# A Mamba scan loop rearranged: quarters of two channel blocks and two batches, C by DMA, input terms on ScalarE and TensorE

**Trace summary.** The page is one execution under the profiler, slowest core; times in us unless marked ns, Lnnn a source line. Parts: engine busy times, 40 slices in busy tenths (PEclk is TensorE's granted clock), DMA queues, the critical chain, the costliest instruction groups (busy, mean ns, idle before and its releaser), DMA issues.

```text
span 1305.8 us, 13270 instructions
## 1 busy us (share of the span) xinstructions
PE 1068.2 (82%) x4024; PEld 611.6 (47%) x4024; DVE 838.3 (64%) x1862; ACT 594.0 (45%) x1403; POOL 467.5 (36%) x705
## 2 busy tenths in 40 slices
PE   8768686878697799966899899889998999987661
PEld 3222222222454345743466656665656566745550
DVE  5389999999578512588566656665666566351225
ACT  4555555555064421133566456654655565221220
POOL 0046464656014420023234243414341522045771
PEclk9979889899887899987999999999999999978995
DMA  9700000000140000000000000000000000006553
GB/s 333 216 1 1 0 1 0 1 0 1 64 206 1 1 0 1 30 1 1 1 1 1 1 1 1 1 2 0 1 1 2 0 1 1 1 23 228 194 175 107
DMA packets 25317, 52.09 MB, mean 40 GB/s; under 512 B 2648, under 2 KB 20060, under 8 KB 24480
## 3 DMA queue, kind: packets, MB, share of 16 engines
q1 hardware_dynamic: 20512, 34.85, 7.8%
q0 software_dynamic: 4736, 16.40, 3.7%
HBM read 41.91 MB, written 17.59 MB: 46 GB/s over the span
## 4 chain that ended last, share of the span: by engine, by line
PE 36%; DVE 22%; ACT 11%; issue 6%; POOL 5%; DMA 1%; SPq 0%; DVEq 0%; POOLq 0%; ACTq 0%
PE psum L603 4%; PE psum L812 4%; PE psum L713 4%; DVE arena L1387 4%; PE psum L789 3%; PE psum L893 3%; PE psum L747 3%; DVE arena L1587 3%; PE psum L737 2%; ACT arena L1159 2%; PE psum L611 2%; ACT psum L999 2%; ACT arena L1016 2%; DVE arena L1598 2%; PE psum L802 2%
## 5 line engine op out<-in xcount | busy, mean ns | idle before, releaser
L1856 POOL TENSOR_TENSOR arena<-arena 128x1024 f32<-128x1024 f32 x64 | 150.9, 2358 | 175.7 <-DVE arena L1387 175.7
L1387 DVE TENSOR_TENSOR_SCAN arena<-psum,arena 128x1024 f32<-128x1024 f32 x64 | 146.6, 2290 | 12.4 <-ACT psum L999 7.4
L1587 DVE TENSOR_REDUCE arena<-psum 128x1 f32<-128x512 f32 x128 | 87.9, 687 | 96.5 <-PE psum L789 53.3
L1896 POOL TENSOR_TENSOR arena<-arena 128x512 f32<-128x512 f32 x48 | 52.8, 1099 | 261.6 <-DVE arena L1566 261.3
L497 PE MATMUL psum<-arena 128*128 128x512 f32 x256 | 134.4, 650 | 12.6 <-POOL arena L1856 12.6
L812 PE MATMUL psum<-arena 128*128 128x256 f32 x512 | 123.9, 384 | 5.6 <-ACT arena L1174 5.6
L789 PE MATMUL psum<-arena 128*128 128x512 f32 x256 | 123.0, 605 | 2.7 <-ACT arena L1133 2.7
L999 ACT ACTIVATE psum<-arena 128x1024 f32<-128x1024 f32 x64 | 71.6, 1118 | 111.0 <-DVE arena L1387 110.9
L812 PEld LDWEIGHTS psum<-arena 128*128 128x128 f32 x512 | 97.7, 192 | 46.1 <-issue 27.4
L1159 ACT ACTIVATE arena<-psum,arena 128x512 f32<-128x512 f32 x128 | 98.5, 781 | 5.6 <-DVE arena L1589 5.6
L1174 ACT ACTIVATE arena<-psum 128x512 f32<-128x512 f32 x128 | 73.5, 597 | 58.1 <-PE psum L802 57.3
(11 more groups left out here) (262 smaller groups left out, 2029.7 us busy)
## 6 DMA issues: line engine op xcount, KB each, us to landing
experts_of<-in_moe SPq DMA_DIRECT2D x3, 2048.0 KB, 24.4
arena<-in_attn SPq DMA_DIRECT2D x1, 5408.0 KB, 23.8
rows_of<-arena SPq DMA_DIRECT2D x1, 3983.5 KB, 32.6
arena<-in_ffn SPq DMA_DIRECT2D x1, 3136.0 KB, 10.3
arena<-in_in SPq DMA_DIRECT2D x4, 512.0 KB, 5.6
arena<-in_ctx SPq DMA_DIRECT2D x1, 2048.0 KB, 15.5
arena<-rows_to SPq DMA_DIRECT2D x8, 256.0 KB, 5.4
arena<-rows_of SPq DMA_DIRECT2D x1, 1285.0 KB, 14.9
```

Of the source, the lines that this page charges most:

```text
L1387: dve.tensor_tensor_scan(H[:, it % 2, :], bank(4, 2), DBU[:, it % 2, :], 0.0, ALU.mult, ALU.add)\
L1587: step(dve.tensor_reduce(nmax[:, g % 4:g % 4 + 1], bank(2 * (h % 2) + m), AX.X, ALU.max, negate=True))
L1856: pool.tensor_tensor(HC[:, it % 3, :], H[:, it % 2, :], CB[:, it % 2, :], ALU.mult)\
```

**Starting point.**

| | us |
|---|---|
| time, median of 3 runs | 1311.73 (1309.19 to 1313.2) |
| profiled execution: its own time | 1307.71 |
| profiled execution: span | 1305.8 |
| TensorE busy in the span | 1068.2 (82%) |
| VectorE busy | 838.3 (64%) |
| ScalarE busy | 594.0 (45%) |
| GpSimd busy | 467.5 (36%) |
| the 64 scans (L1387), VectorE | 146.6 |
| the 64 input terms (L1370), VectorE | 76.9 |
| first scan starts, last gating of y ends | 64.6, 332.3 |

**Reference program.**

```python
def _L0_attn_ref(x, W_in, conv_w, conv_b, W_x, W_dt, b_dt, A_log, D, W_out):
    xs, z = jnp.split(x @ W_in.T, 2, axis=-1)
    ...
    u = silu(conv)
    x_dbl = u @ W_x.T
    dt_r = x_dbl[..., :dt_rank]
    Bm = x_dbl[..., dt_rank:dt_rank + d_state]
    Cm = x_dbl[..., dt_rank + d_state:]
    dt = jax.nn.softplus(dt_r @ W_dt.T + b_dt)
    A = -jnp.exp(A_log)
    dA = jnp.exp(dt[..., None] * A)
    dBu = dt[..., None] * Bm[:, :, None, :] * u[..., None]

    def step(h, inp):
        dA_t, dBu_t, C_t = inp
        h = dA_t * h + dBu_t
        y = jnp.einsum('bds,bs->bd', h, C_t)
        return (h, y)
    ...
    y = (jnp.moveaxis(ys, 0, 1) + u * D) * silu(z)
    return y @ W_out.T
```

**Patch.** The loop again has 64 steps, but a step now takes a quarter: two of the four channel blocks and two of the four batches, side by side in 1024 columns. So a row of B or C has only 512 tokens and serves both blocks. The C rows are stored once to DRAM and come back by one DMA a step, spread over the partitions, into four buffers. In two of three steps the input term is made by ScalarE: dt u is turned once per quarter, so that tokens lie on the partitions, ScalarE multiplies each of four token tiles by B as a scale per partition, and eight TensorE transposes put the term into PSUM. In these steps the decay goes to SBUF. In every third step VectorE makes the term as before, with B from one bank read for both blocks. Decays are made in two halves. The sum over the states runs three steps behind. Softplus (`softplus`, `softplus_out`) and gating (`gate_y`) do per quarter what they did per block, on as many elements; their part of the diff is left out. The zeroing of the row buffers and the copies of the experts' weights in DRAM are issued after the loads of the next layers' weights.

```diff
@@ -118,13 +118,37 @@
 DT_BANKS = (4, 6, 0, 4)
+STEPS = NBLK * NS
+HALF = T // 2
+def on_act(it):
+    return it % 3 != 0
+def act_terms(it):
+    return len([i for i in range(it + 1) if on_act(i)])
+def dve_terms(it):
+    return it + 1 - act_terms(it)
+def quarter(buffer, k):
+    n, q = k // 2, k % 2
+    return buffer[:, 2 * q:2 * q + 2, n * HALF:(n + 1) * HALF]
@@ -215,17 +239,23 @@
...
         DTU = view(wb.take(NBLK * T)).rearrange("p (m t) -> p m t", m=NBLK)
-        DTR = view(wb.take(T))
+        DTR_ = wb.take(T)
+        DTR = view(DTR_)
+        BCF = view(wb.take(T))
         assert wb.at <= c_start
...
         loop = Region(c1.take(9 * T)[0])
-        DBU = view(loop.take(2 * T)).rearrange("p (i t) -> p i t", i=2)
+        DBU = view(loop.take(T))
         H = view(loop.take(2 * T)).rearrange("p (i t) -> p i t", i=2)
         HC = view(loop.take(3 * T)).rearrange("p (i t) -> p i t", i=3)
-        CB = view(loop.take(2 * T)).rearrange("p (i t) -> p i t", i=2)
+        CB = view(loop.take(2 * T)).rearrange("p (i t) -> p i t", i=4)
+        TB = [view(at).rearrange("p (t d) -> p t d", t=4) for at in (loop.take(T), DTR_)]
+        DA = view((c_start, 2 * T)).rearrange("p (i t) -> p i t", i=2)
+        DTUT = view(XT_).rearrange("p (i t d) -> p i t d", i=2, t=4)
+        BT = view((wb_start + 10 * T, NT * 2 * NS)).rearrange("p (t n) -> p t n", t=NT)
         SPZ = view((wa_start, NBLK * T)).rearrange("p (m t) -> p m t", m=NBLK)
...
@@ -350,6 +380,7 @@
...
         assert b6.at <= c_start
+        bc_rows = nc.dram_tensor("bc_rows", (2 * NS, T), F32, kind="Internal").ap()
         consts6 = Region(total)
...
@@ -365,6 +396,7 @@
...
         rows_in = [sem(f"rows_in{n}") for n in range(len(LOADS6))]
+        c_in = [sem(f"c_in{n}") for n in range(4)]
         w_in = [sem(f"w_in{n}") for n in range(WB6)]
...
@@ -388,6 +420,19 @@
...
             sp.dma_start(pos_i[:, :], dram["pos"]).then_inc(ld["pos"], 16)
+            sp.wait_ge(S["bc_copied"], 1)
+            sp.dma_start(bc_rows, BCF[0:2 * NS, :]).then_inc(S["bc_out"], 16)
+            sp.wait_ge(S["bc_out"], 16)
+            for it in range(STEPS):
+                n, st = it // (2 * NS), it % NS
+                if it >= 4:
+                    sp.wait_ge(S["hc_ready"], it - 3)
+                sp.dma_start(CB[:, it % 4, :], bc_rows[NS + st:NS + st + 1, n * HALF:(n + 1) * HALF].broadcast_to([P, HALF]))\
+                  .then_inc(c_in[it % 4], 16)
+            sp.wait_ge(S["x_added"], NT)
+            sp.dma_start(ffn_all, dram["ffn"]).then_inc(ld["ffn"], 16)
+            sp.dma_start(attn_all, dram["attn"]).then_inc(ld["attn"], 16)
             sp.wait_ge(S["const_ready"], 1)
...
@@ -395,10 +440,6 @@
...
                              dram["moe"][:, at:at + NE * KD * EF].rearrange("p (e c) -> p e c", e=NE)).then_inc(S["moved"], 16)
-            sp.wait_ge(S["x_added"], NT)
-            sp.dma_start(ffn_all, dram["ffn"]).then_inc(ld["ffn"], 16)
-            sp.dma_start(attn_all, dram["attn"]).then_inc(ld["attn"], 16)
             sp.wait_ge(S["x_added"], 3 * NT)
...
@@ -489,35 +530,64 @@
...
                 def sum_y(it):
-                    m, s = it // NS, it % NS
+                    k, st = it // NS, it % NS
                     pe.wait_ge(S["hc_ready"], it + 1)
-                    if s == 0 and m > 0:
-                        pe.wait_ge(S["y_used"], m)
-                    for n in range(2):
-                        mm = pe.matmul(bank(6 + n), ident, HC[:, it % 3, n * 512:(n + 1) * 512],
-                                       start=(s == 0), stop=(s == NS - 1))
+                    if st == 0 and k > 0:
+                        pe.wait_ge(S["y_used"], k)
+                    for j in range(2):
+                        mm = pe.matmul(bank(4 + j), ident, HC[:, it % 3, j * HALF:(j + 1) * HALF],
+                                       start=(st == 0), stop=(st == NS - 1))
                     mm.then_inc(S["hc_summed"], 1)
+                def spread_b(it):
+                    n, st = it // (2 * NS), it % NS
+                    if it > 0:
+                        pe.wait_ge(S["dbu_ready"], dve_terms(it) - 1)
+                    pe.matmul(bank(6), sel3[0:N3, st:st + 1].broadcast_to([N3, P]), bc3[0:N3, n * HALF:(n + 1) * HALF],
+                              start=True, stop=True).then_inc(S["b_ps"], 1)
+                def turn_dtu(k, r):
+                    n, q = k // 2, k % 2
+                    pe.wait_ge(S["dt_ready"], k + 1)
+                    pe.wait_ge(S["turned_copied"], 1 + 2 * k + r)
+                    for t in range(2):
+                        for j in range(2):
+                            at = n * HALF + (2 * r + t) * P
+                            mm = pe.transpose(psum[:, 7, (2 * t + j) * P:(2 * t + j + 1) * P], DTU[:, 2 * q + j, at:at + P], ident)
+                    mm.then_inc(S["turned_ps"], 1)
+                def turn_term(it):
+                    i = act_terms(it) - 1
+                    pe.wait_ge(S["tb_ready"], i + 1)
+                    if it >= 2:
+                        pe.wait_ge(S["h_ready"], it - 1)
+                    for t in range(4):
+                        for j in range(2):
+                            mm = pe.transpose(psum[:, 2 * (it % 2) + j, t * P:(t + 1) * P], TB[i % 2][:, t, j * P:(j + 1) * P], ident)
+                    mm.then_inc(S["dbt_ps"], 1)
+                pe.wait_ge(ld["ident"], 16)
+                pe.wait_ge(S["bc_copied"], 1)
+                for i in range(NT):
+                    mm = pe.transpose(psum[:, 7, i * 2 * NS:(i + 1) * 2 * NS], BCF[0:2 * NS, i * P:(i + 1) * P],
+                                      ident[0:2 * NS, 0:2 * NS])
+                mm.then_inc(S["turned_ps"], 1)
                 pe.wait_ge(S["bc_ready"], 2)
-                pe.wait_ge(ld["ident"], 16)
-                for it in range(NBLK * NS):
-                    s = it % NS
-                    if it > 0:
-                        pe.wait_ge(S["dbu_ready"], it)
-                    for n in range(2):
-                        mm = pe.matmul(bank(n), sel3[0:N3, s:s + 1].broadcast_to([N3, P]), bc3[0:N3, n * 512:(n + 1) * 512],
-                                       start=True, stop=True)
-                    mm.then_inc(S["b_ps"], 1)
-                    if it > 0:
-                        pe.wait_ge(S["c_copied"], it)
-                    for n in range(2):
-                        mm = pe.matmul(bank(2 + n), sel3[0:N3, NS + s:NS + s + 1].broadcast_to([N3, P]),
-                                       bc3[0:N3, n * 512:(n + 1) * 512], start=True, stop=True)
-                    mm.then_inc(S["c_ps"], 1)
-                    if it > 1:
-                        sum_y(it - 2)
-                sum_y(NBLK * NS - 2)
-                sum_y(NBLK * NS - 1)
+                spread_b(0)
+                turn_dtu(0, 0)
+                turn_dtu(0, 1)
+                for it in range(STEPS):
+                    k, st = it // NS, it % NS
+                    if it + 1 < STEPS and not on_act(it + 1):
+                        spread_b(it + 1)
+                    if on_act(it):
+                        turn_term(it)
+                    if st in (8, 9) and k + 1 < 4:
+                        turn_dtu(k + 1, st - 8)
+                    if it >= 3:
+                        sum_y(it - 3)
+                for it in range(STEPS - 3, STEPS):
+                    sum_y(it)
                 pe.wait_ge(S["y_ready"], NBLK)
...
@@ -968,41 +1038,81 @@
...
                 act.activation(a_neg, a_log, ACT.Exp).then_inc(S["a_exp"], 1)
...
+                def turned(k, r):
+                    act.wait_ge(S["turned_ps"], 1 + 2 * k + r + 1)
+                    act.activation(DTUT[:, k % 2, 2 * r:2 * r + 2, :].rearrange("p t d -> p (t d)"), bank(7), ACT.Copy)\
+                       .then_inc(S["turned_copied"], 1)
+                def decay(it):
+                    k, st = it // NS, it % NS
+                    if st == 0:
+                        act.wait_ge(S["dt_ready"], k + 1)
+                    if on_act(it):
+                        i = act_terms(it) - 1
+                        if i >= 2:
+                            act.wait_ge(S["h_ready"], [x for x in range(it) if on_act(x)][i - 2] + 1)
+                        dst = DA[:, i % 2, :]
+                    else:
+                        if it >= 2:
+                            act.wait_ge(S["h_ready"], it - 1)
+                        dst = bank(2 * (it % 2), 2)
+                    for j in range(2):
+                        c = (2 * (k % 2) + j) * NS + st
+                        e = act.activation(dst[:, j * HALF:(j + 1) * HALF], quarter(DT, k)[:, j, :], ACT.Exp,
+                                           scale=a_neg[:, c:c + 1])
+                    e.then_inc(S["da_ready"], 1)
+                def term(it):
+                    k, st = it // NS, it % NS
+                    i = act_terms(it) - 1
+                    act.wait_ge(S["turned_copied"], 1 + 2 * (k + 1))
```

(137 more changed lines are left out.)

**After the run.** Change in run time: -2.8%.

The changed kernel took 1272.72 us (median of 4 runs, 1270.72 to 1275.1) against 1310.46 us of the kernel before in the same comparison. The ratio is 0.9717, with a 95% interval of 0.968 to 0.9754: 37.7 us less.

What follows compares the result with a forecast made beforehand. The prediction took VectorE to bound the 64-step Mamba loop. Its sum was -50.5 (input terms) + 9 (TensorE) + 3 (softplus) + 4 (start) = -34.5 us, so 1277 us, range 1260 to 1297 us.

Steps and rivals of the forecast that it cites:

- Removed: 50.5 us: VectorE in the Mamba loop: 42 of 64 input terms of 1.20 us go, all on the path, 50.5 us less.
- TensorE comes close to VectorE's pace: 7 to 10 us: Mamba loop: TensorE's added work nearly matches VectorE's pace, some 8.8 us for three steps at clock 0.93; charged 7 to 10 us.
- 8.2 us for three steps at full clock: TensorE in the loop: three sums, two bursts of eight transposes and one spread of B, against 8.07 us of VectorE.
- the pauses in which the prediction let TensorE catch up: Mamba loop: TensorE, behind at some 8.8 us for three steps, catches up while VectorE makes softplus and gates y.
- The feared case: TensorE at 1.2 GHz through most of the loop: three steps take 5.5 us more, kernel near 1390 us; slower 0.05.
- ScalarE fits, softplus costs 3 us more: ScalarE in the loop: 7.2 us for three steps fits; softplus with table loads stalls about 3 us per quarter, 3 more in all.
- Start of the loop: 4 us: Before step 1: one more copy on VectorE and the chain turn, copy, multiply, turn add 4 us.
- GpSimd's 2.36 us fits under 2.69: Mamba loop: GpSimd's product of 2.36 us a step fits under 2.69, with no charge in the sum.
- the 12 us of gaps ahead of the scans: VectorE in the Mamba loop before the change: some 12 us of gaps in all, beside 3.49 us a step.
- Moving the experts' copies behind the loop: Expert copies move behind the loop, where nothing waits for them early: 0 us.

**Why the prediction was right, and which of its steps missed.**

The prediction was 1277 us, in a range of 1260 to 1297; 1272.72 were measured. The main cause is the one it named. The Mamba loop is bound by VectorE, and the change takes 42 of its 64 input terms of 1.20 us away, 50.5 us; ScalarE makes them and TensorE turns them (the turned terms). With all 64 terms put back on VectorE and the rest of the change kept, the loop took 260.1 us instead of 231.0 and the kernel 1298.6 us. So 29 us of the loop's gain of 36.7 come with the terms. Some of the other steps missed, and that the total is within 4 us is partly luck: their errors nearly cancel.

1. *Removed: 50.5 us.* Right as a count; the 22 terms left cost 1.20 us each. VectorE's busy time in the loop fell by 45.4 only: its operations of softplus and gating took 4.1 us more in sum, most of it by how they meet GpSimd's products (shown below).

2. *TensorE comes close to VectorE's pace: 7 to 10 us.* The size came out near, but not by this mechanism. Apart from the start of the loop VectorE waited 6.1 us for turned terms, and a gap of 2.24 us that the profile puts down to issue ends as a burst of TensorE's transposes ends (255.65 + 1.91 = 257.56, and the scan starts at 257.65). The prediction gave TensorE 8.2 us for three steps at full clock against 8.07 of VectorE. It had added the durations of records that overlap. At full clock TensorE did the work of three steps, two bursts of eight transposes, three sums (four matmuls each) and one spread of B, from 110.11 to 117.23 us, in 7.1 us from start to start:

```profile
110.11 1.03 PE L566 MATMUL psum<-arena 128*128 128x128 f32 x8
110.98 1.89 PE L538 MATMUL psum<-arena 128*128 128x512 f32 x4
112.70 0.38 PE L546 MATMUL psum<-arena 96*128 96x512 bf16 x1
112.92 1.04 PE L566 MATMUL psum<-arena 128*128 128x128 f32 x8
113.79 3.60 PE L538 MATMUL psum<-arena 128*128 128x512 f32 x8
117.23 1.04 PE L566 MATMUL psum<-arena 128*128 128x128 f32 x8
```

With a third buffer for the states VectorE ran at 7.85 us for three steps from 225 to 248 us and did not wait for TensorE there. The waits come where TensorE had idled, while VectorE made softplus or gated y, and came back at half clock (1.2 GHz), where a burst of transposes takes 1.9 us instead of 1.04 and a sum up to 3.75 instead of 1.89:

```profile
98.79 1.94 PE L566 MATMUL psum<-arena 128*128 128x128 f32 x8 [5.02 <-DVE arena L1510]
100.53 3.62 PE L538 MATMUL psum<-arena 128*128 128x512 f32 x4
...
215.26 1.97 PE L566 MATMUL psum<-arena 128*128 128x128 f32 x8 [7.60 <-ACT arena L1089]
217.88 3.12 PE L538 MATMUL psum<-arena 128*128 128x512 f32 x4
...
252.10 3.75 PE L538 MATMUL psum<-arena 128*128 128x512 f32 x4 [4.50 <-POOL arena L1978]
255.65 1.91 PE L566 MATMUL psum<-arena 128*128 128x128 f32 x8
```

The granted clock was 0.61 from 98 to 106 us, 0.67 from 215 to 223 and 0.72 from 250 to 262. Waits of 1.14, 2.09 and 0.76 us, 4.0 of the 6.1, and the gap of 2.24 stand in these stretches. So the pauses in which the prediction let TensorE catch up are those after which it was late. This is read from the trace; no run changed the clock alone. With half of TensorE's sum left out in 14 of 16 steps, the waits for turned terms apart from the start fell to 0.7 us and the loop up to its last scan to 219.5 us from 223.9; the gap stayed. The feared case, TensorE at 1.2 GHz through most of the loop, did not come: the granted clock in the loop was 0.90 of full speed in both kernels (the 0.93 of the prediction is that of 164 to 320 us).

3. *ScalarE fits, softplus costs 3 us more.* It fits: with three of four terms on ScalarE the loop fell by another 8.9 us, to 222.2. But softplus did not cost more in waits for ScalarE's decays: VectorE waited 4.9 us for them, where it had waited 6.0 (7.4 less the wait before the first scan). The sizes were somewhat low: a 512-column decay into SBUF took 0.66 us (two take 1.32) against an estimate of 0.65, and four quarter pieces 1.69 to 1.70 against 4 x 0.415 = 1.66.

4. *Start of the loop: 4 us.* Too little. The first scan starts 3.1 us later, and scans 1 and 2 wait 3.92 and 0.53 for the chain turn, copy, multiply, turn: 7.5 us.

5. *GpSimd's 2.36 us fits under 2.69.* This step failed. On average GpSimd's product fits into a third of VectorE's three steps, but the average is not what binds. A scan needs the buffer whose product was started two steps earlier. Where a scan follows a scan with no input term between them, product (2.33 to 2.37 us) and two hand-overs stand against one scan of 2.20. The trace shows 11 waits of 0.39 us, 4.3 us in all, in about half of the groups of three steps. With a third buffer for the states each of these waits was gone, the loop took 226.8 us instead of 231.0, and three steps took 7.85 us instead of 8.35.

6. *Not in the sum at all: the decay made a step ahead.* The change also gives the decays two pairs of banks, so that they no longer wait for the scan before. In the kernel before, VectorE lost 6.0 us to decays and 4.0 to the spreading of B; the prediction counted only the 12 us of gaps ahead of the scans, and those ahead of the input terms are 4.1 more. With all input terms on VectorE the loop was still 7.6 us shorter than before; with the decays tied to the scan before them as well it took 273.0 us, and the kernel 1318.6. So in the kernel with all terms on VectorE running ahead is worth 13 us; in the changed kernel it was not taken away alone. Some 5 of the 13 (273.0 against 267.7 in the kernel before) only cover what the change itself made worse, above all a decay made in two halves, 1.30 us instead of 1.12, which without running ahead shows as 0.25 us of wait in nearly each step.

The sum as measured, in the profiled executions: 50.5 off; 5.1 back in VectorE's busy time (4.1 of it in softplus and gating); 8.7 back as net idle time of VectorE in the loop (start 4.5, turned terms 6.1, GpSimd 4.3, the gap of 2.2; against it about 1 less for decays, 4.0 less for B, some 3 less of small gaps); 3.1 later at the start; 0.2 behind the loop. That is 33.4 us, and it was forecast as 34.5.

Moving the experts' copies behind the loop cost nothing that shows, as forecast: what lies behind the loop took 973.5 us before and 973.7 after, far inside its scatter of 968 to 980.

What stays open: the stretch behind the loop took 968 to 980 us in eight profiles, and the granted clock there differs from one to the next (0.80 to 0.86 between 250 and 310 us behind the loop). What sets it was not tried. The two kernels with three buffers for the states stand at the long end (978.3 and 979.7), but so does one without a third buffer (979.1). Nor is it known why the kernel with the lightened sum, whose loop is shorter in the trace, took 1276.7 us in the median of its runs.

**What to carry to other kernels.**

When work is moved off the bounding engine, add up for each helper not only its time per round but the chain through the smallest ring of buffers: one buffer too few turned a fitting 2.36 us into 11 waits of 0.39. Take a helper's time per round from start to start, as the durations of overlapping records add up to too much (8.2 us where 7.1 were needed), and ask at what clock TensorE comes back from each pause of the loop. A change of this size has side effects of the size of its error bar, here a decay made ahead (13 us where it was measured) and a longer start (7.5 us); list every wait ahead of the bounding engine in the profile before, and ask of each whether it survives. And where a move gives back only part of what it took off, try the next notch of the same knob: three of four terms gave another 8.9 us in the loop.

**What the runs showed of the hardware.**

**VectorE and GpSimd block each other in whole instructions.** These are lines of the changed kernel's timeline in the first softplus inside the loop, then in the second:

```profile
88.52 0.67 DVE L1458 TENSOR_SCALAR arena<-arena 128x1024 f32<-128x1024 f32 x1
88.68 2.72 POOL L1978 TENSOR_TENSOR arena<-arena 128x1024 f32<-128x1024 f32 x1 [3.78 <-DVE arena L1510]
89.23 3.26 DVE L1460 TENSOR_TENSOR arena<-arena 128x1024 f32<-128x1024 f32 x1
...
145.70 2.37 POOL L1978 TENSOR_TENSOR arena<-arena 128x1024 f32<-128x1024 f32 x1 [1.02 <-DVE arena L1510]
146.66 1.97 DVE L1458 TENSOR_SCALAR arena<-arena 128x1024 f32<-128x1024 f32 x1
148.66 1.23 DVE L1460 TENSOR_TENSOR arena<-arena 128x1024 f32<-128x1024 f32 x1
```

In the first, GpSimd's product starts while the 0.67 us operation runs and takes 2.72 us instead of 2.37; the next operation of VectorE, 1.23 us when alone, starts beside it and takes 3.26: it ends 1.09 us after the product (92.49 against 91.40). In the second, the product was first, and the 0.67 us operation takes 1.97 and ends 0.56 after it. The scans, with one input in SBUF and one in PSUM, took 2.26 to 2.29 us with a product beside them or not. The Trainium skill, page "SBUF — State Buffer", section "SBUF: two separate sides", says that VectorE and GpSimd share a pair of ports as "an exclusive lock, not a bandwidth split", taken for a whole instruction, by VectorE's operations with two inputs in SBUF or in a two-port mode. The trace agrees in all of these lines. So a change that shifts the meeting of two engines changes durations that no edit touched: here by most of 4.1 us.

**A loop with half of the sum left out was granted a lower clock.** With half of the sum left out in 14 of 16 steps, TensorE's busy time in the loop went from 176.65 to 141.84 us and the granted clock of the loop from 0.90 to 0.84:

```profile
66.67:295.12 228.45, 141.84 (x529) 78.48 (x529) 201.67 (x115) 167.89 (x317) 151.13 (x64) 0.84 0.22 69
```

The last sum of the loop, 1.99 us in the changed kernel, took 3.78, after TensorE had been idle for 2.36 us. The Trainium skill, page "TensorE: Matmul & The Clock Gate", section "What's actually happening", says that the default state is the throttled one and that activity releases it. This row agrees, and so do the lines shown above, in which TensorE comes back from 5.0 us of idling at half clock. But the busy time of the whole loop does not give the clock: with all input terms back on VectorE, TensorE was busy for less, 149.57 of 260.09 us, and the loop was granted 0.89:

```profile
66.71:326.80 260.09, 149.57 (x318) 55.02 (x318) 249.26 (x157) 99.03 (x141) 151.00 (x64) 0.89 0.19 61
```

So in this case work taken from TensorE was in part paid back in the matmuls that remained, 1.8 us in the last sum; which loops lose clock in this way the runs do not show.
